# Test-time-training scan: the bias snapshot as two fp32r halves, multiplied in two passes of 512 columns

**Profile.** One profiled execution on the slowest core, in us unless ns is written; L12 is line 12 of the kernel. 1 busy time (PEld: TensorE's weight loads), 2 busy tenths in 40 slices (PEclk: granted clock), 3 DMA queues, 4 the chain that ended last, 5 costly groups with the idle time before them and its releaser, 6 DMA issues. The chain is left out here.

```text
span 2029.1 us, 34768 instructions
## 1 busy us (share of the span) xinstructions
PE 1888.4 (93%) x12632; PEld 1425.2 (70%) x12632; DVE 1213.4 (60%) x2400; ACT 979.8 (48%) x2117; POOL 1031.0 (51%) x904
## 2 busy tenths in 40 slices
PE   5898899998989999889899989999999999999998
PEld 3676777665666665577787867777777777777776
DVE  4562566677786774457335446666666666666663
ACT  3332556555565655544434426444444444444442
POOL 5444567556565654420134337555555555555552
PEclk9898999999999999979999999999999999999999
DMA  7785657335333633241678871232233223222321
GB/s 241 272 304 185 222 164 270 110 115 206 115 113 110 213 107 103 63 137 58 223 244 268 275 261 42 94 115 94 91 127 115 85 83 131 109 76 79 111 98 43
DMA packets 157112, 297.97 MB, mean 147 GB/s; under 512 B 20240, under 2 KB 97296, under 8 KB 150288
## 3 DMA queue, kind: packets, MB, share of 16 engines
q1 hardware_dynamic: 155856, 294.70, 43.0%
q10 hardware_dynamic: 1088, 1.05, 0.2%
HBM read 221.52 MB, written 74.19 MB: 146 GB/s over the span
## 5 line engine op out<-in xcount | busy, mean ns | idle before, releaser
L1979 POOL TENSOR_SCALAR probs<-probs,rsum 128x512 f32<-128x512 f32 x256 | 396.5, 1568 | 246.3 <-DVE rsum L2115 246.3
L2079 ACT ACTIVATE p_tok<-bank 128x512 fp32r<-128x512 f32 x256 | 154.9, 608 | 343.5 <-PE bank L2019 343.4
L2111 DVE TENSOR_REDUCE nmax<-bank 128x1 f32<-128x512 f32 x256 | 158.9, 683 | 95.1 <-PE bank L2011 95.1
L2121 DVE TENSOR_TENSOR p_tok<-bank,p_tok 128x512 fp32r<-128x512 f32 x256 | 173.3, 679 | 15.9 <-ACT p_tok L2079 15.8
L2071 ACT ACTIVATE probs<-bank,nmax 128x512 f32<-128x512 f32 x256 | 173.0, 693 | 3.3 <-DVE nmax L2111 3.3
L60 PE MATMUL bank<-xs,ffn_w 128*128 128x512 f32 x352 | 153.0, 435 | 13.9 <-issue 9.2
L1467 POOL TENSOR_TENSOR y_pieces<-y_tok,y_pieces 128x512 fp32r<-128x512 f32 x48 | 65.5, 1379 | 184.6 <-ACT y_pieces L1672 184.5
L2019 PE MATMUL bank<-ident,probs 128*128 128x128 f32 x1024 | 156.1, 276 | 2.8 <-DVE p_tok L2121 2.8
L2019 PEld LDWEIGHTS bank<-ident,probs 128*128 128x128 f32 x1024 | 121.9, 140 | 50.8 <-issue 27.2
L1101 DVE SCALAR_TENSOR_TENSOR pt<-bank,t_mask 128x256 f32<-128x256 f32 x256 | 91.7, 413 | 92.7 <-PE bank L883 91.3
L61 PE MATMUL bank<-xs,ffn_w 128*128 128x512 f32 x352 | 138.8, 394 | 0.0
(11 more groups left out here) (277 smaller groups left out, 4971.4 us busy)
## 6 DMA issues: line engine op xcount, KB each, us to landing
ffn_w<-ffn_pieces SPq DMA_DIRECT2D x120, 512.0 KB, 3.7
uvo<-uvo_pieces SPq DMA_DIRECT2D x15, 2048.0 KB, 8.8
wq<-wq_pieces SPq DMA_DIRECT2D x16, 1536.0 KB, 6.4
ffn_pieces<-stage SPq DMA_DIRECT2D x30, 512.0 KB, 4.1
xs<-xn_pieces SPq DMA_DIRECT2D x4, 2048.0 KB, 7.9
y_tok<-in_gup SPq DMA_DIRECT2D x32, 256.0 KB, 3.6
wk<-wk_pieces SPq DMA_DIRECT2D x16, 512.0 KB, 3.7
ffn_w<-ffn_pieces SPq DMA_DIRECT2D x16, 384.0 KB, 3.4
```

Of the source, the lines that this page charges most:

```text
L1979: nc.gpsimd.tensor_scalar(probs[:, u % 8, :], probs[:, u % 8, :], rsum[:, u % 8:u % 8 + 1], None, ALU.mult).then_inc(norm_done, 1)
L2079: nc.scalar.activation(p_tok[:, Q % 2, 0, :, hh * P:(hh + 1) * P], banks[4 + u % 2][:].rearrange("p (k q) -> p k q", k=NBLK), ACT.Copy).th ...
L2111: nc.vector.tensor_reduce(nmax[:, u % 8:u % 8 + 1], banks[u % HG][:], axis=X_AXIS, op=ALU.max, negate=True).then_inc(max_done, 1)
L2121: nc.vector.tensor_tensor(p_tok[:, Q % 2, 1, :, q], banks[4 + u % 2][:].rearrange("p (k q) -> p k q", k=NBLK), p_tok[:, Q % 2, 0, :, q].bi ...
```

**Timings so far.**

| | us |
|---|---|
| median of 3 runs | 2028.1 (2024.35 to 2031.59) |
| profiled execution, its time | 2030.79 |
| profiled execution, span | 2029.1 |
| TensorE matmul busy in the span | 1888.4 (93%) |
| VectorE / ScalarE / GpSimd busy in the span | 1213.4 / 979.8 / 1031.0 |
| 360 to 840 us: TensorE busy | 438.0 of 480 |
| 360 to 840 us: VectorE / ScalarE / GpSimd busy | 334.6 / 276.6 / 265.2 |

**Task.**

```python
def step(carry, x):                      # one chunk; 32 of them in order
    W1_s, b1_s = carry
    xq, xk, xv, eta_mb = x
    Z1 = xk @ W1_s + b1_s
    grad = _ln_fused_l2_bwd(Z1, xv - xk, ln_w, ln_b)
    Attn1 = jnp.tril(xq @ xk.swapaxes(-1, -2))
    b1_bar = b1_s - jnp.tril(eta_mb) @ grad
    Z1_bar = xq @ W1_s - eta_mb * Attn1 @ grad + b1_bar
    last_eta = eta_mb[:, :, -1, :, None]
    W1_new = W1_s - (last_eta * xk).swapaxes(-1, -2) @ grad
    b1_new = b1_s - jnp.sum(last_eta * grad, axis=-2, keepdims=True)
    return (W1_new, b1_new), xq + _ln(Z1_bar, ln_w, ln_b)
...
x = x + _L0_attn_ref(xn, ...) + _L0_ffn_ref(xn, ...)      # FFN: silu(g) * u, then down
```

**Patch.** The bias snapshot `s_z`, one fp32 tile that GpSimd writes in two operations, becomes two fp32r tiles, `s_zh` (the rounded value) and `s_zl` (the rest), that VectorE writes in four. `base` multiplies each by `of_seq` (one column for each sequence, repeated over 128 columns, so 512 columns at once), where before there were four fp32 matmuls of 128 columns; each of these is two matmul instructions in the trace. ScalarE squares the outputs from `o_sb`, the copy in SBUF, and no more from the bank, and `base` no longer waits for the square. The tile of the down products, `dn_sb`, is now the same as that of the up products, `up_sb`, with waits that keep the two apart.

```diff
@@ -561,13 +561,15 @@
             xs = s("xs", [P, 2, NF, TB], F32R)
             fw = s("ffn_w", [P, NWP, 2, NF, P], F32R)
             hid_hi, hid_lo = s("hid_hi", [P, 4, TB], F32R), s("hid_lo", [P, 4, TB], F32R)
-            silu_g, up_sb, hid, dn_sb = [s(n, [P, 2, TB]) for n in ("silu_g", "up_sb", "hid", "down_sb")]
+            silu_g, up_sb, hid = [s(n, [P, 2, TB]) for n in ("silu_g", "up_down_sb", "hid")]
+            dn_sb = up_sb
             acc = s("ff_acc", [P, NF, TB])
             kz = s("kz", [P, 2, NF * BATCH, 2, CHUNK])
             ktz = s("ktz", [P, HID])
             wx = s("w_x", [P, NF * BATCH, NF, HD])
             wc, wsx = s("w_snap", [P, 2, HX]), s("w_snap_x", [P, BATCH, P])
-            s_z = s("s_snap", [P, 2, HID])
+            s_zh, s_zl = s("s_snap_hi", [P, 2, HID], F32R), s("s_snap_lo", [P, 2, HID], F32R)
+            of_seq = s("of_seq", [P, BATCH], F32R)
             cst = s("cst", [P, 2, HX])
             w_sb, t1, t2 = [s(n, [P, HX]) for n in ("w_state", "t1", "t2")]
             sqz = t2
@@ -594,7 +596,7 @@
              kz_done, kt_ready, kt_done, qbd_done, gbd_done, p_ready, pt_done, o_done, base_done, ocopy_done, osq_done, ovar_ready, ostd_done, orec_done,
              oxh_done, oy_done, oq_done, own, zero_done, f_ready, ev_gate, ev_up, ev_down, prod_done, hhi_done, hlo_done, acc_done,
              grad_in, xs_in, acc_in, acc_out) = [sem("ttt_" + x) for x in names.split()]
-            wx_zero = sem("ttt_wx_zero")
+            wx_zero, seq_done = sem("ttt_wx_zero"), sem("ttt_seq_done")
             cst_in = [sem("ttt_cst_in0"), sem("ttt_cst_in1")]
             grad_out = [sem("ttt_grad_out0"), sem("ttt_grad_out1")]
             fw_in = [sem(f"ttt_fw_in{i}") for i in range(NWP)]
@@ -630,6 +632,8 @@
             ended = lambda n, i: [j for j in range(len(JOBS)) if seg(n, i)[0] <= last[j] < seg(n, i)[1]]
             kind_of = lambda j: JOBS[j][1]
             nth = lambda j: sum(kind_of(i) == kind_of(j) for i in range(j))
+            ups_before = lambda j: sum(kind_of(i) == "up" for i in range(j))
+            downs_before = lambda j: sum(kind_of(i) == "down" for i in range(j))
             ev_sem = dict(gate=ev_gate, up=ev_up, down=ev_down)
             DOWN_T = len(THIRDS) * NF
             HALVES = (slice(0, TB // 2), slice(TB // 2, TB))
@@ -708,19 +712,12 @@
                                                     k_t[:].rearrange("p g (b l) -> p g b l", b=BATCH)[:, :, :, CHUNK * n:CHUNK * n + CHUNK],
                                                     cols[:, e:e + 1], None, ALU.mult).then_inc(kz_done, 1)
 
-                    def snapshot_s(S):
-                        if S >= 1:
-                            pool.wait_ge(ssum_done, 2 * STEPS_PER_SUPER * S)
-                        if S >= 2:
-                            pool.wait_ge(base_done, NF * (S - 1))
-                        for e in range(2):
-                            nc.gpsimd.tensor_scalar(s_z[:, S % 2, :].rearrange("p (x e d) -> p x e d", e=2, d=HD)[:, :, e, :], hd(s_sum[:]),
-                                                    cols[:, e:e + 1], None, ALU.mult).then_inc(sz_done, 1)
-
                     def sum_s(n):
                         pool.wait_ge(sg_done, n + 1)
                         if n >= 1:
                             pool.wait_ge(ssum_done, 2 * n)
+                        if n % STEPS_PER_SUPER == 0:
+                            pool.wait_ge(sz_done, 4 * (n // STEPS_PER_SUPER + 1))
                         nc.gpsimd.tensor_scalar(sg_tok[:], sg[:, n % 2, :], ntok15[:], None, ALU.mult).then_inc(ssum_done, 1)
                         pool.wait_ge(ssum_done, 2 * n + 1)
                         nc.gpsimd.tensor_tensor(s_sum[:], s_sum[:], sg_tok[:], ALU.add).then_inc(ssum_done, 1)
@@ -777,13 +774,10 @@
                     nc.gpsimd.memset(sg_bd[:], 0.0).then_inc(zero_done, 1)
                     nc.gpsimd.memset(grad_bd[:], 0.0).then_inc(zero_done, 1)
                     spread_k(1)
-                    snapshot_s(0)
                     for n in range(END):
                         ffn(n, 0)
                         if n < NSTEP:
                             sum_s(n)
-                            if (n + 1) % STEPS_PER_SUPER == 0 and n + 1 < NSTEP:
-                                snapshot_s((n + 1) // STEPS_PER_SUPER)
                         ffn(n, 1)
                         if n + 2 < NSTEP:
                             spread_k(n + 2)
@@ -885,14 +879,16 @@
 
                     def base(G):
                         S, g = G // NF, G % NF
-                        pe.wait_ge(sz_done, 2 * (S + 1))
+                        pe.wait_ge(sz_done, 4 * (S + 1))
                         pe.wait_ge(wsx_done, G + 1)
+                        pe.wait_ge(seq_done, 1)
                         if G >= 1:
                             pe.wait_ge(ocopy_done, G)
-                            pe.wait_ge(osq_done, G)
-                        for b in range(BATCH):
-                            nc.tensor.matmul(obank[:, b * SUPER:(b + 1) * SUPER], s_z[:, S % 2, g * P:(g + 1) * P],
-                                             cols[:, 2 + b:3 + b].broadcast_to([P, SUPER]), start=(b == 0), stop=False, skip_group_check=True)
+                        per_seq = of_seq[:].unsqueeze(2).broadcast_to([P, BATCH, SUPER])
+                        nc.tensor.matmul(obank[:].rearrange("p (b l) -> p b l", b=BATCH), s_zh[:, S % 2, g * P:(g + 1) * P], per_seq,
+                                         start=True, stop=False, skip_group_check=True)
+                        nc.tensor.matmul(obank[:].rearrange("p (b l) -> p b l", b=BATCH), s_zl[:, S % 2, g * P:(g + 1) * P], per_seq,
+                                         start=False, stop=False, skip_group_check=True)
                         for b in range(BATCH):
                             ins = nc.tensor.matmul(obank[:, b * SUPER:(b + 1) * SUPER], wsx[:, b, :], q_t[:, g, span(S, b)],
                                                    start=False, stop=False, skip_group_check=True)
@@ -1008,12 +1004,15 @@
                             elif kind == "up":
                                 if x >= 2:
                                     act.wait_ge(prod_done, 2 * (x - 1))
+                                if downs_before(j):
+                                    act.wait_ge(acc_done, downs_before(j))
                                 nc.scalar.activation(up_sb[:, x % 2, :], bank[:], ACT.Copy, scale=ff_sc[:, 1, o:o + 1]).then_inc(ev_up, 1)
                                 if kind_of(j + 1) == "down":
                                     high(j)
                             else:
                                 if x >= 2:
                                     act.wait_ge(acc_done, x - 1)
+                                act.wait_ge(prod_done, 2 * ups_before(j))
                                 nc.scalar.activation(dn_sb[:, x % 2, :], bank[:], ACT.Copy,
                                                      scale=small[:, SM["down_s"] + o:SM["down_s"] + o + 1]).then_inc(ev_down, 1)
 
@@ -1069,7 +1068,8 @@
                             nc.scalar.activation(o_sb[:], obank[:], ACT.Copy).then_inc(ocopy_done, 1)
                             if G >= 1:
                                 act.wait_ge(ovar_ready, G)
-                            nc.scalar.activation(o_sq[:], obank[:], ACT.Square).then_inc(osq_done, 1)
+                            act.wait_ge(ocopy_done, G + 1)
+                            nc.scalar.activation(o_sq[:], o_sb[:], ACT.Square).then_inc(osq_done, 1)
                         if ps:
                             spread_grad(ps[1])
                         ffn(n, 2)
@@ -1093,6 +1093,19 @@
                             r = slice(32 * x, 32 * x + 32)
                             nc.vector.tensor_copy(wx[r, :, x, :], hd(w_sb[r, :])).then_inc(wx_dve, 1)
 
+                    def snapshot_s(S):
+                        if S >= 1:
+                            dve.wait_ge(ssum_done, 2 * STEPS_PER_SUPER * S)
+                        if S >= 2:
+                            dve.wait_ge(base_done, NF * (S - 1))
+                        by_e = lambda tile: tile[:, S % 2, :].rearrange("p (x e d) -> p x e d", e=2, d=HD)
+                        for e in range(2):
+                            nc.vector.tensor_scalar(by_e(s_zh)[:, :, e, :], hd(s_sum[:]), cols[:, e:e + 1], None, ALU.mult).then_inc(sz_done, 1)
+                        for e in range(2):
+                            dve.wait_ge(sz_done, 4 * S + 1 + e)
+                            nc.vector.scalar_tensor_tensor(out=by_e(s_zl)[:, :, e, :], in0=hd(s_sum[:]), scalar=cols[:, e:e + 1],
+                                                           in1=by_e(s_zh)[:, :, e, :].bitcast(F32), op0=ALU.mult, op1=ALU.subtract).then_inc(sz_done, 1)
+
                     def factors(p, tiles):
                         dve.wait_ge(p_ready, p + 1)
                         if p >= 2:
@@ -1103,9 +1116,11 @@
```

(4 more changed lines are left out.)

**Predicted.** It took TensorE's fixed, nearly always busy order as the bound, stopped by VectorE's gradient and ScalarE's square. 2028.1 - 11 + 2 = 2019 us, 8 times in 10 between 2010 and 2029.

**Outcome.** The edit hardly moved the run time (-0.48%).

The changed kernel takes 2020.51 us (median of 8 runs, 2013.75 to 2021.6) against 2026.66 us of the kernel before, measured beside it: ratio on record 0.9952, 95% interval 0.9939 to 0.9966, so faster by 0.5%. The two medians by themselves differ by 6.2 us (0.9970); the ratio is not their quotient, and how it was formed is not on record. The spans of the two profiled executions differ by 10.3 us. Much of the spread between runs goes with TensorE's granted clock, taken as its mean over a run: 46 runs of the kernel before, taken with the experiments, reach from 2023.34 us at 0.984 to 2037.6 at 0.977 (correlation of time and clock -0.84). Compared at one clock, 0.980, three runs of the changed kernel took 2017.99 to 2020.61 us and eight of the kernel before 2029.26 to 2032.28.

The account below looks back on a forecast made before the run.

Parts of the forecast that it names:

- a shorter base product on TensorE's queue: Where a group of outputs opens in the scan: 0.7 us less in each of sixteen groups, 11 us gained.
- what was added: Snapshot operations on VectorE, counted as 1 us, and waits for the shared buffer, counted as 1 us: 2 us lost.
- The main cause: In steps opening a group, z waits for TensorE's queue; a shorter product without the square's wait (6.3 us) brings z forward.
- the turn from fp32r to fp32: On TensorE at the base product: about 0.25 us left for it within the new 0.94 us, against 1.67 us before.
- The snapshot on VectorE: Four operations of 0.93 us in each of four super-chunks, mostly in idle time: 15 us if all exposed, counted as 1.
- The shared buffer: Up eviction waits for GpSimd's last down addition, two pieces of 0.74 us; a 2.8 us up job normally between: 1 us.
- the way to a slower end: GpSimd late after down products, up evictions holding ScalarE and TensorE 1.5 to 2 us at eleven places: 2037 us; slower 0.11.

**Why the forecast held, and where its sum was off.**

The forecast was 2019 us: 11 us gained by a shorter base product on TensorE's queue, and 2 us lost to what was added, 9 us in all. Measured were 2020.51 us, 0.9952 of before (0.9939 to 0.9966). The profiled executions differ by 10.3 us, the two medians by 6.2. The mechanism was right; that the total came out so near is in part luck, since terms that were mis-sized offset each other.

**The main cause held: TensorE has less to do and to wait for where the product with the bias snapshot opens a group of outputs.** In the group that the forecast read, the stretch from the start of the last FFN pass to that of the product with the W snapshot fell from 1.67 to 0.72 us; over all sixteen groups these stretches sum to 27.4 us before and 14.5 after. A step of the scan that opens a group became shorter by about as much (from 18.51 to 17.64 us in one, counted from one z product to the next), while its neighbour that opens none stayed (16.76 and 16.75). In twelve of the sixteen steps that open a group nothing else differs by much: two in which the product had not waited before gained 0.46 and 0.43 us, nine gained 0.87 to 0.96, and a late one 0.22, because TensorE stood 0.69 us there (at 775.52 us) for ScalarE's `q_bd`, a wait that is new: 9.5 us together. Half of the gain is the product: at full clock two fp32r passes of 512 columns take 0.43 to 0.51 us in place of 0.89 to 0.97 for eight fp32 instructions. The other half is the wait for ScalarE's square of the outputs. The changed kernel with that wait alone put back took 0.9968 of before. That gain of 0.32% is the product's together with what the moved snapshot and the shared buffer make; these two with product and wait as before took 0.9989 (0.9975 to 1.0004). The kernel before with the wait alone taken away took 0.998. The two gains, 0.32% and 0.20%, come to 0.52% for the 0.48% of the whole change, which their intervals allow. The Trainium skill says on its page "FP8 and Floating Point Precision", section "TensorE Precision Notes", that true fp32 takes four passes through the array; the trace agrees, since 0.89 to 0.97 us for 512 columns in fp32 is 3.9 to 4.2 times the 0.23 us of an fp32r pass.

**A term that no run shows: 0.25 us for the turn from fp32r to fp32.** The forecast put 0.23 + 0.46 + 0.25 = 0.94 us for the new stretch, so 0.7 us of gain in each of sixteen groups, 11 us. In the group that it read 0.72 us were measured: the fp32 product behind the second fp32r pass starts 0.22 us after it, no later than a third pass would. What looked like the price of the turn was part of the wait. In the kernel before, the fp32 product started 0.23 us after the FFN pass in the three groups in which it did not wait, one of them here:

```profile
758.91 0.39 PE L62 MATMUL bank<-xs,ffn_w 128*128 128x512 f32 x1
759.14 1.05 PE L894 MATMUL bank<-cols,s_snap 128*128 128x128 f32 x8
```

Over the fifteen groups at full clock the new stretch is 0.88 us in the mean, near the 0.94, since the product still waits for ScalarE's copy of the outputs to SBUF in four of them (1.0 us in all from 360 to 840 us). The old one is 1.75 in the mean, and not 1.67. So the sixteen stretches gave 12.9 us and not 11.

**The snapshot on VectorE was booked as a cost of 1 us, and is a gain.** The kernel before with the snapshot alone moved took 0.9985 of before (0.9973 to 0.9997), some 3 us less. The forecast took GpSimd's two operations as 0.93 us each and overlooked what they wait for: in the kernel before GpSimd stood 13.5 us in two waits for the last product that read the old snapshot, with FFN work in line behind it. When that wait moved to VectorE, an engine with slack, two steps became shorter, from 20.16 to 17.25 us (an estimated 1.5 of it TensorE's clock, which fell there before) and from 18.19 to 16.14. The wait could be read in the trace of before.

**The shared buffer was booked at 1 us and costs more.** Alone it makes the kernel slower, 1.0018 of before (1.0008 to 1.0027). The argument was that ScalarE has a whole up job of 12 passes between its last eviction of a down product and the next of an up product, so that GpSimd has added the down product before its tile is overwritten. At ten of the eleven places the up eviction did not wait for GpSimd. Behind the z product of step 31, the last one, ScalarE was itself late with the down eviction, since z's square and root come first in its order; so down and up were evicted one behind the other, the up had to wait 1.39 us for GpSimd, and the stretch from there to the next W product took 2.9 us more. About 1.3 of it is TensorE's longer wait (3.83 for 2.51 us) and the rest its clock, granted 0.64 behind that wait in place of 1.00. That is the mechanism named as the way to a slower end, at one place instead of eleven. Its clock part is not the buffer's alone: with the snapshot moved and no shared buffer TensorE waited 2.55 us at this place, and was granted 0.60 behind it.

**What the sum does not explain.** At the last group's W product the changed kernel is 12.0 us ahead of the kernel before (824.95 against 836.95), of which 0.7 was there at the first z product (199.70 against 200.40), a start that differs between executions anyway: with the wait alone taken away it was 197.18. At the first product of the next stage it is 10.9 us ahead, at the end of the span 10.3. In the first part of that loss stands a new wait of TensorE for ScalarE's `q_bd`, 0.79 us at 831.36; the rest was not followed up. TensorE's clock fell, with FFN passes 0.43 us apart, in the steps from z 0 and z 11 of both kernels, in those from z 15, 19 and 31 of the changed kernel and in those from z 16 and 23 of the kernel before, which moves a step by about 1 to 1.5 us either way; where an effect above was read from such a step, the clock's share is given or estimated beside it. Whole runs show the clock too: its mean is 0.980 over the eight runs of the changed kernel and 0.982 over 46 runs of the kernel before, whose times fall by 15 us for each 0.01 of clock. I estimate from this slope that some 3 us of what TensorE's queue gained went to the lower clock.

**What to carry to other kernels.**

An engine that is kept full and works in a fixed order is sped up by what shortens its own queue at a place where others wait for it: count start to start, not busy time, and count a wait that ends there as part of the stretch. Before moving an operation off an engine, look at what it waits for and what stands in line behind it; here two operations of 0.93 us kept GpSimd standing for up to 8.1 us. A buffer that is shared to save room adds an edge between engines, and here it cost at the one place of eleven where the engine in the middle was late for another reason; the distance at the other ten did not show that.

**What the runs showed of the hardware.**

In these traces no gap belongs to the turn from fp32r to fp32 matmuls: where nothing has to be waited for, they start 0.22 to 0.23 us behind a 512-column fp32r pass, as another fp32r pass does, where I had allowed 0.25 us more. A product whose moving operand repeats four columns 128 times each (`of_seq`) runs at nearly the same spacing as one that reads 512 different columns: 0.22 to 0.29 us to the next product for 0.23 (at full clock). TensorE's clock does not follow the length of a single wait: behind 2.03 us of idle time at 606 us of the kernel before it was granted 0.59 in the next 4 us, behind 2.01 us at the same place after the change 1.00.

```profile
608.00:612.00 4.00, 4.00 (x16) 0.59 0.24 70
```

```profile
602.00:606.00 4.00, 3.71 (x50) 2.39 (x50) 2.57 (x8) 2.41 (x8) 1.75 (x2) 1.00 0.22 66
```

The first line is a window of the kernel before (us, TensorE busy, granted clock, DMA share, GB/s), the second one of the changed kernel with the busy times of all engines ahead of the clock (TensorE, its weight loads, VectorE, ScalarE, GpSimd).
